# Graph network kernel: masked instead of bounded gather index in eight hops and in the gather of x

**Profile.** One profiled execution on the slowest core, in us unless ns is written; L12 is line 12 of the kernel. 1 busy time (PEld: TensorE's weight loads), 2 busy tenths in 40 slices (PEclk: granted clock), 3 DMA queues, 4 the chain that ended last, 5 costly groups with the idle time before them and its releaser, 6 DMA issues. The chain is left out here.

```text
span 9332.0 us, 77454 instructions
## 1 busy us (share of the span) xinstructions
PE 5706.7 (61%) x19953; PEld 3078.5 (33%) x19953; DVE 5329.1 (57%) x14589; ACT 3223.6 (35%) x5537; POOL 6368.2 (68%) x6274
## 2 busy tenths in 40 slices
PE   6656565665669956464646300498997986710397
PEld 5623232332335423232323100143333653400264
DVE  4235454544546566665656578644458975520596
ACT  0034343443423334342424201243444763300254
POOL 7777777777777577777777777775770007767477
PEclk7578787878879978787877655699998998855698
DMA  6764332332369823232323222222333542222353
GB/s 163 125 147 123 102 102 87 105 101 87 104 168 261 234 92 102 82 101 89 101 86 99 82 77 80 68 73 70 80 81 121 190 147 75 78 51 54 97 174 120
DMA packets 1086302, 1021.92 MB, mean 110 GB/s; under 512 B 653551, under 2 KB 709245, under 8 KB 1073313
## 3 DMA queue, kind: packets, MB, share of 16 engines
q1 hardware_dynamic: 847422, 884.62, 30.5%
q0 software_dynamic: 200480, 130.29, 7.4%
q10 hardware_dynamic: 37955, 2.05, 0.4%
HBM read 494.44 MB, written 599.31 MB: 117 GB/s over the span
## 5 line engine op out<-in xcount | busy, mean ns | idle before, releaser
L815 POOL DMA_INDIRECT gathered<-u,place_of_source x1564 | 1640.2, 1049 | 512.7 <-issue 475.3
L815 POOL DMA_INDIRECT gathered<-hop,place_of_source x1564 | 1606.6, 1027 | 506.9 <-issue 475.4
L848 DVE TENSOR_TENSOR weighted<-gathered,bank 128x512 f32<-128x512 f32 (+1 forms) x490 | 335.7, 685 | 1394.3 <-DMA gathered<-hop,place_of_source 681.4
L862 DVE SCALAR_TENSOR_TENSOR sums<-sums,same_as_before,weighted 128x64 f32<-128x64 f32 x3510 | 985.7, 281 | 96.2 <-DVE weighted L848 40.7
L814 POOL DMA_INDIRECT gathered<-x,row_of_source x782 | 765.2, 978 | 305.9 <-issue 232.3
L875 DVE SCALAR_TENSOR_TENSOR first_node_sum<-sums,ends_first,first_node_sum 128x64 f32<-128x64 f32 x2786 | 776.2, 279 | 7.0 <-DVE sums L862 5.9
L531 PE MATMUL bank<-dense_tmp,mean 128*128 128x512 f32 x980 | 530.3, 657 | 79.6 <-ACT dense_tmp L540 78.2
L2699 POOL DMA_INDIRECT out_dram<-lane_out,node_to_write x392 | 395.8, 1010 | 216.2 <-issue 116.4
L815 POOL DMA_INDIRECT gathered<-y,place_of_source x391 | 405.8, 1038 | 187.0 <-issue 118.8
L836 PE MATMUL bank<-sums,goes_on_into 128*128 128x64 f32 x22 | 7.3, 434 | 854.1 <-DVE sums L862 854.1
L531 PE MATMUL bank<-dense_a,center 128*128 128x512 f32 x588 | 419.6, 828 | 158.8 <-DVE dense_a L555 107.1
(11 more groups left out here) (533 smaller groups left out, 14366.4 us busy)
## 6 DMA issues: line engine op xcount, KB each, us to landing
head_sums<-head_sums SPq DMA_DIRECT2D x98, 1024.0 KB, 4.7
y<-conv_out SPq DMA_DIRECT2D x294, 256.0 KB
conv_out<-y SPq DMA_DIRECT2D x245, 256.0 KB, 3.2
hop<-sums SPq DMA_DIRECT2D x196, 256.0 KB, 2.1
turned<-rows_turned SPq DMA_DIRECT2D x196, 256.0 KB, 2.7
cat<-turned SPq DMA_DIRECT2D x196, 256.0 KB
u<-conv_out SPq DMA_DIRECT2D x196, 256.0 KB, 2.0
lane_raw<-x SPq DMA_DIRECT2D x196, 256.0 KB, 3.7
```

What stands on the lines that cost most here:

```text
L815: return e.indirect_dma_start(out=into, out_offset=None, in_=tab, in_offset=at, bounds_check=top, oob_is_err=False)
L848: e.tensor_tensor(weighted[g % 2][:, 0:n, :], st.rows_of(g), over(st.weight[:, cols], D), ALU.mult).then_inc(st.weighed.handle, 1)
L862: e.scalar_tensor_tensor(s[:, k, :], b, go[:, t:t + 1], m[:, k, :], ALU.mult, ALU.add).then_inc(st.summed.handle, 1)
```

**Starting point.**

- median of 3 runs: 9334.75 us (9333.66 to 9336.35)
- profiled execution: time / span: 9333.71 us / 9332.0 us
- busy: PE, DVE, ACT, POOL: 5706.7, 5329.1, 3223.6, 6368.2 us
- DMA share of 16 engines: hardware queue q1, software queue q0: 30.5%, 7.4%
- read / written in HBM: 494.44 MB / 599.31 MB

**Task.**

```
def _tag_conv(x, row, col, norm, W, b):      # row = src, col = dst
    out = x @ W[0]
    h = x
    for k in range(1, K + 1):                # K = 5
        msg = h[row] * norm[:, None]
        h = segment_sum(msg, col, num_segments=N_NODES)
        out = out + h @ W[k]
    return out + b
...
norm = dis[row] * edge_weight * dis[col]     # dis = deg ** -0.5, and 0 where deg is 0
h = leaky_relu(_tag_conv(x, row, col, norm, W0, b0), 0.01)
h = leaky_relu(_tag_conv(h, row, col, norm, W1, b1), 0.01)
...
x = _layernorm(x + h)                        # three more layers and layernorms follow
src = randint(0, 100000);  dst = sort(min(int(100000 * uniform() ** 2), 99999))
```

**Change tried.** The index of a source without in-edges becomes 2^23 + 128·4·j + p for its node's block j and partition p, a row number that lies in the table, with bit 23 on top. `found` keeps the number with that bit masked off, `numbered` (the scratch `d`) the whole number, from which the later layers' index `comb` is made as before. Three downward hops and five upward hops gather without a bound; `top` keeps its bound, with the masked index. All of these rows are multiplied by a `norm` of 0. The gather of x at dst takes its index from `found`, which is loaded from dst by three DMAs of its own ahead of those into `dsti`, and has no bound either.

```
-    def feed_vector(e, st, g, wd=None):
+    def feed_vector(e, st, g, wd=None, numbered=None):
...
-            e.tensor_copy(found[:, cols], ring[g % RING][:, 0:n, 0].bitcast(I32))
+            e.tensor_scalar(found[:, cols], ring[g % RING][:, 0:n, 0].bitcast(I32), ABSENT - 1, None, ALU.bitwise_and)
+            e.tensor_copy(numbered[:, cols], ring[g % RING][:, 0:n, 0].bitcast(I32))
...
-                hops.append(Stage(hop[k - 1], RP - 1, found, norm, "hop", into=hop[k]))
+                hops.append(Stage(hop[k - 1], None, found, norm, "hop", into=hop[k]))
             top = Stage(hop[HOPS - 1], RP - 1, found, norm, "top")
...
-            ups = [Stage(utab[k + 1], RP - 1, found, norm, "up", k) for k in range(HOPS - 1, -1, -1)]
+            ups = [Stage(utab[k + 1], None, found, norm, "up", k) for k in range(HOPS - 1, -1, -1)]
...
             def xc_gpsimd(e):
-                e.wait_ge(*dst_in(48))
-                last_row = e.to_reg(N - 1)
+                e.wait_ge(*taken(48))
...
-                        gather(e, x, dsti[:, t:t + 1], flat(ring[i])[:, k * D:(k + 1) * D], last_row).then_inc(xc_got[i].handle, 16)
+                        gather(e, x, found[:, t:t + 1], flat(ring[i])[:, k * D:(k + 1) * D], None).then_inc(xc_got[i].handle, 16)
...
-                e.tensor_scalar(absent, table[:, :, :, 0], 0.0, float(ABSENT + 1), ALU.is_equal, ALU.mult).then_inc(tv.handle, 1)
+                some_row = one_hot[0].rearrange("p s q -> p (s q)")[:, DB * K8:2 * DB * K8].rearrange("p (j k) -> p j k", k=K8)
+                e.tensor_scalar(some_row, step_row[:, 0:DB].rearrange("p (j a) -> p j a", a=1).to_broadcast([P, DB, K8]),
+                                float(RP // DB // P * P), icol[:, 0:1], ALU.mult, ALU.add).then_inc(tv.handle, 1)
                 e.wait_ge(*tv(5))
+                e.tensor_scalar(some_row, some_row, float(ABSENT + 1), None, ALU.add).then_inc(tv.handle, 1)
+                e.wait_ge(*tv(6))
+                e.scalar_tensor_tensor(absent, table[:, :, :, 0], 0.0, some_row, ALU.is_equal, ALU.mult).then_inc(tv.handle, 1)
+                e.wait_ge(*tv(7))
...
+                    e.dma_start(found[0:FULL, 0:T], whole(dst)).then_inc(taken.handle, 16)
+                    e.dma_start(found[FULL:P, 0:REST], rest(dst)).then_inc(taken.handle, 16)
+                    e.dma_start(found[0:P, T:C], col(dst[0:(P - 1) * T + 1:T])).then_inc(taken.handle, 16)
...
                 def _(e):
+                    e.memset(found[:], 0)
                     e.memset(dsti[:], NO_NODE)
...
-                            feed_vector(e, st, g, wd)
+                            feed_vector(e, st, g, wd, d)
...
                         if n == 0:
-                            e.tensor_copy(d[:, 0:T], found[:, 0:T])
```

More of the change, by code:

```diff
@@ L1105, in main @@
             it, ia, counted_ = sem("index_tensor", 3), sem("index_scalar", 1), sem("index_counted", 4)
+            taken = sem("rows_to_take", 16 * 3)
             dst_in, rest_in, tile_in = sem("dst_loaded", 16 * 3), sem("edges_loaded", 16 * 5), sem("edges_loaded", 16 * 6)
             planes_out, planes_in = sem("rows_stored0", 16 * 4), sem("rows_stored1", 16 * 4)
-            sel_, tv = sem("index_vector", 2), sem("index_vector", 6)
+            sel_, tv = sem("index_vector", 2), sem("index_vector", 8)
             stepped, expanded = sem("index_tensor", 1), sem("index_tensor", 1)
@@ L1359, in table_store @@
             def table_store(e, blocks):
-                e.wait_ge(*tv(6))
+                e.wait_ge(*tv(8))
                 for b in blocks:
```

**Effect.** New time over old: 0.9837, so faster.

| | median us | runs | lowest to highest |
|---|---|---|---|
| before | 9334.2 | 4 | 9323.56 to 9336.35 |
| after | 9179.9 | 4 | 9164.59 to 9193.83 |

The ratio is 0.9837, with a 95% interval of 0.9819 to 0.9854: the kernel is 154 us faster. The profiled execution of the changed kernel took 9193.83 us (span 9192.1), the slowest of its four. Against the profiled execution before it is 140 us, so where a part is read from the traces, 140 and not 154 is what has to be explained; the runs of the changed kernel also differ by 29 us among themselves, which e8 and e9 come back to.

The account below looks back on a forecast made before the run. GpSimd's back-to-back gathers were taken to bound all hops, TensorE's pace `top`, and the table's chain with SyncE's list the start. From 9333.7 us, -165.8 + 22 + 9.7 = -134 gave 9200 us, range 9168 to 9240.

Parts of the forecast that it names:

- Bound off in eight stages: Three downward and five upward hops: 3128 gathers each 53 ns shorter without the bound, a gain of 165.8 us.
- the excess over the median is the same with and without a bound; I keep it: Gathers of the hops: mean exceeds median through collisions, equally with or without bound, so the full 53 ns is gained.
- The group waits 0.46 us for its transfers: `top`: 650 more rows a group make DMA work 11.9 us against 11.45, costing 22 us over 48 groups.
- Rival A: `top` hides its added rows, pace stays at 11.45 us a group; 9178 us, chance 0.22.
- the Trainium skill: `top`: HBM limit about 358 GB/s against 276 needed, so no stretch and the sum 22 us lower.
- The start: Before the placed stage: added loads 7.7, memset 0.4 and table operations 1.6 us make it 9.7 us later.
- the unbounded gather of x: Start: saves 20.8 us of GpSimd's time but nothing on the path, where GpSimd already idles; taken as 0.
- The cover of VectorE: Hops: VectorE's waits for gathers, 4.3 us a downward group, exceed the 0.42 us a group gets shorter.
- the 0.64 us a group against 0.42: Last upward hop: VectorE's wait per group against the shortening; if it failed, that stage gives 0 instead of 21 us.
- B: Upward hops: VectorE takes over as the limit and gives back half of the five gains; 9250 us, chance 0.09.
- C: `top`: TensorE's clock falls as it waits at every group, making the kernel slower; 9475 us, chance 0.03.
- D: All gathers: the bound itself costs nothing, something else makes 997 of 944 ns; 9365 us, chance 0.06.

Follow-up runs that it names:

- e8: The e2 kernel with nine memsets put once into VectorE's order, in the last upward hop's second group; 9176.7 us, ratio 0.9822.
- e9: The changed kernel run once more, without edits, for its spread; 9185.1 us, ratio 0.9835.
- e1: The changed kernel with the bound given back to three downward and five upward hops, masked index kept; 9337.2 us, ratio 1.0006.
- e2: The changed kernel with the gather of x as before: index from `dsti`, bounded, no loads of dst into `found`; 9165.3 us, ratio 0.9823.
- e5: The changed kernel with one more 256 KB store a group beside `top`; 9200.0 us.
- e6: The changed kernel with three more 256 KB stores a group beside `top`; 9218.3 us.
- e3: The changed kernel with one row, row 0, for every source without in-edges instead of spread rows; 9440.8 us.
- e7: The changed kernel with two of VectorE's 128x512 operations left out of each group of the last upward hop; 9182.6 us.

**Why the prediction was right, and where its sum was not.**

*Bound off in eight stages: the mechanism right, the size 23 us too high.* The rows of before split by the bound at 997 and 944, and e1 confirms that nothing else is in the 53 ns. Forecast -165.8 us; in the profiled execution -56.1 - 72.1 - 14.5 = -142.7. The term that was mis-sized is "the excess over the median is the same with and without a bound; I keep it". In the kernel before it was nearly the same in the placed stage and the first downward hop, the two that I had divided, but it grew when the bound went, most of all in the upward hops: the gathers from u went from a mean of 1049 to 1003 ns and those from y from 1038 to 995, so 46 and 43 ns were gained in place of 53. Over 1564 + 391 gathers that is 15 us. The page's lines of after:

```profile
L814 POOL DMA_INDIRECT gathered<-u,place_of_source x1564 | 1569.1, 1003 | 511.6 <-issue 475.8
...
L814 POOL DMA_INDIRECT gathered<-y,place_of_source x391 | 389.2, 995 | 188.1 <-issue 119.0
```

Most of the rest is in the downward hops, where the gathers gained 50 ns (3.5 us), and behind the last gather of the last hop (2 us). In e2 the same eight stages came out at -56.9 - 76.0 - 31.2 = -164.1 us, within 2 us of the forecast: there the last hop's gathers had gained 85 ns. So the size of this term isn't one number; by this hop alone it moves some 17 us from one execution to the next. That the excess comes from VectorE's operations lying beside a gather's making is what the timelines suggest: over the last hop, gathers that overlap the first 128x512 add of `x1_rows` (L1523) were on average 255 ns over the shortest in the changed kernel and 81 in e2, gathers that overlap the multiply L849 4 and 5 ns; 106 of the 391 were over 100 ns too long in the changed kernel, and 58 in e2. No run here shows it alone.

*"The group waits 0.46 us for its transfers": the step that failed.* Forecast +22 us, measured +0.2. It had added a cost per row to a share of busy time, as if 1.00 were the engines' limit. The share went to 1.04 in windows of 50 us, and to 1.08 in e5 with TensorE busy throughout, so 1.00 is no limit. The added rows were cheaper too: all 149 gathers together took 11.9% and not the 15% forecast, which is 20 ns a row in place of 25 (estimates, 0.119 x 3200 us/19072). By that share the queues add up to 101.6%, and the same rule would have asked for 0.18 us a group, 9 us in all; so the smaller cost explains 13 of the 22 us, and the wrong limit the rest. Rival A described this stage, at a chance of 0.22. For this mix TensorE's pace held at 301 GB/s (e5) and did not at the 345 that e6 asked for. By the Trainium skill ("DMA: Bandwidth & Descriptors", Specifications) the limit is about 358 GB/s for a core. It had the sign right against my sum. No window of 50 us in e5 or e6 reached it (the highest is 339, in e6, with TensorE already waiting), while slices of 5 us passed it (377 in e5, where TensorE did not wait, and 394 in e6), so for such a slice it isn't a limit here.

*The start: right.* Forecast +9.7 us at 421.74; measured +10.2 there (431.91). VectorE's first use came 9.35 us later (7.7 + 0.4 forecast), and three table operations in the place of one took 1.6 us more, as forecast; 0.8 of their sum was gone again by 431.91. At the placed stage +7.7 us was left, since SyncE's list behind took 2.5 us less. And the unbounded gather of x gave nothing, as said: GpSimd's waits for SyncE's stores rose from 12.1 to 38.2 us in total, and e2 shows the bound there to be free.

*The cover of VectorE: right.* It still waits for gathers in 46 groups of a downward hop (183.1 us against 193.6). In the last hop the 0.64 us a group against 0.42 were as thin as feared, with 22 waits left of 46, and that did no harm: among the kernels with the same code there, where it waits least, the stage is shortest.

*Rivals B, C and D did not happen.* D is refuted by the medians of 944 and by e1. C's clock stayed at 1.00 even in e6, and fell only in e3, where the transfers were several times dearer.

The forecast of 9200 us was 20 us over the median of 9179.9 and 6 us over the profiled execution: two errors of the opposite sign, -23 and +22 us, cancelled in that execution; that was luck. What is left are 2 us of the start and 5.4 us in the last line of the table, to which the sum had given nothing. The number was closer than its terms.

**What to carry to other kernels.**

Here a bounds check cost its 53 ns on every gather, and the transfers that it skipped gave nothing back, even in `top` with its DMA share of 0.92; look at the medians of bounded and unbounded gathers in one trace before trusting that skipping is cheap. An index that replaces it has to be spread: one shared address turned a gain of 154 us into a loss of 110. A transfer moved or a load added at the head of an in-order queue is paid by whoever is last in the chain from that queue, even where the gathers that asked for it become shorter.

**What the runs showed of the hardware that was not expected.**

- A bounded gather took GpSimd 997 ns with 36.5% and with all of its rows fetched, and neither the 997 nor the 944 ns of an unbounded one changed when 64% of the rows were one row (e3).
- With 64% of the rows read at one address of 256 B, the rows cost the DMA engines 4.4 times as much a byte in `top` as spread rows, and 5.5 times in a downward hop (64.1% of 533 us against 12.2% of 512); spread over 128 addresses they cost no more than over the table (12.0% against 11.9%).
- The DMA share in a window can be over 1 (1.08 at 331 GB/s), and up to 1.08, at 307 GB/s in e5, it held nothing up.
- One stage with the same code took 526 to 544 us from execution to execution, along with how often VectorE found a gather missing. The part ahead of the placed stage varied too: it took 570 to 586 us with the loads of dst into `found`, and 562 to 574 without them. The other stages of the kernels with spread rows and no added stores repeat within some 8 us.
- The medians of a gather are 944 and 997 ns on two of the chips and 947 and 1000 ns on a third (e5 to e7), 53 ns apart on each.
